# A two-layer decoder on eight cores: output weights loaded early, the context strand in seven steps, a new order of steps

## The chip, the cores and the metric

The kernel runs on the 8 cores of one Trainium2 chip, one sequence of 256 tokens on each core, with no traffic between the cores. The metric is the device time in microseconds (us) of the slowest core. Every instruction stream is written by hand in Bass, with semaphores between the engines.

## The reference, cut to what matters

Two decoder layers work on `x` (8 x 256 x 128, float32). The change touches the first block of the first layer, and a side computation of the second layer that needs only the context:

```
q, k, v = relu(x@Wq)*SCALE, relu(x@Wk), x@Wv      # 64 heads of 64, per token
out[i] = sum_d q[i,d] * sum_j k[j,d]*v[j,:]       # heads attend to heads, within one token
out = out / (q_norm + EPS);  x = layernorm(x + out.reshape(s, 4096) @ Wo + bo)
...                                               # cross attention, experts, delta rule
k_in = elu(ctx@Wk2)+1;  kv_in = k_in*(ctx@Wv2)    # second layer's cross attention
x = layernorm(x + (elu(x@Wq2)+1) * (kv_in + cumsum(kv_in)) / cumsum(k_in))
...                                               # second experts
```

`Wq`, `Wk`, `Wv` are 128 x 4096 and `Wo` is 4096 x 128, 2 MB each.

## The kernel before, in words

The tokens of a core are two tiles of 128 (t = 0, 1). Each part of the work is a **strand**, a generator on each engine that yields after each named step: F (front: keys, values, queries of the first attention), G0 and G1 (that attention's outputs for a tile, `g_*`), W0 and W1 (the product with `Wo`, `w_*`), X (the context strand, `x_*`), C0 and C1 (cross attention and first experts), D, S0, S1 (delta rule), T0, T1 (rest of the second layer). The string `ORDER` lists how many steps of which strand come next; `run()` walks it, so all engines issue their instructions in that one order, each engine strictly in its own sequence.

F has 33 uses of the front half of PSUM: 16 of keys (L335 on TensorE, summed by VectorE at L379), the first values, a sum over the halves, then q0, v1, q1, v2 to v7, q7 (L344). ScalarE drains the values (L360), VectorE the queries (L389). A use waits for the drain of its own banks.

G of a tile has five groups of tokens (`OUT_GROUPS`). TensorE fills a bank pair (L424). Groups 0, 2 and 4 are divided straight from PSUM by VectorE (L452, L453, L456). Groups 1 and 3 (`STAGED`) are copied by ScalarE to one staging buffer (L437), VectorE makes the reciprocals (L452, L453), GpSimd multiplies (L464), and only then can the buffer be used again. W waits for all five groups of its tile (`out_dve` at 3, `out_scaled` at 2), runs eight steps of products (L478), and after a copy by ScalarE (L496) a fold (L486) that leads to the first layernorm.

X has four steps: keys, values, prefix, prefix2. In the last, VectorE runs L596 to L610 (a scaling of small weights, the last elementwise parts of the prefix strand, two scans along the tokens, a reciprocal, two products, two copies, a negation); TensorE makes the product of two small weights (L561, L562) for it. ScalarE has two exponentials at L576 and L578, the second behind a wait for `small_loaded`, the last of the small inputs. The fourth step stands behind two of G0's groups.

The queue of SP issues the loads: keys' weights in eight parts, queries' and values' weights in four, small inputs between them, then `Wo` in four chunks (L1515), each of two DMAs of 512 KB that bring the same part to either half of the partitions, so 4 MB in all; each chunk over the place of queries' and values' weights that two more uses of each have freed (`front_filled` waits). f_w goes to the keys' weights' place after W0's products.

Of the kernel before, what the change touches and what calls it, by code (L numbers as in the profile page):

```python
# [73 lines left out]
W_CHUNKS = 4  # L74
KU = HA // 4
# [27 lines left out]
def staged_before(i):  # L103
# [8 lines left out]
    "W": ["wo"] * WO_SLOTS + ["fold", "norm"],  # L112
    "X": ["keys", "values", "prefix", "prefix2"],
    "C": ["turn", "query", "score0", "score1", "shift", "turned0", "turned1", "values", "unturn", "scale", "back", "norm", "norm2", "turn2"]
# [10 lines left out]
ORDER = """  # L125
    F:18 X:1 F:5 X:1 F:2 X:1 F:8 G0:2 X:1 G0:3 G1:1 W0:1 G1:1 W0:3 G1:2 W0:3 G1:1 W0:2 W1:2 W0:1 W1:1 C0:2 W1:1 C0:1
    W1:2 C0:1 W1:2 C0:1 W1:1 C0:1 C1:1 W1:1 C1:1 C0:1 C1:1 C0:1 C1:1 C0:1 C1:1 C0:3 C1:1 C0:2 C1:1 C0:2 C1:2 C0:1
    C1:1 C0:1 C1:2 C0:1 C1:1 C0:1 C1:1 C0:1 C1:1 C0:1 C1:2 C0:2 C1:1 C0:1 C1:3 C0:1 C1:5 C0:1 C1:1 D:2 S0:4 S1:1
    S0:2 S1:1 S0:1 S1:1 S0:2 S1:1 S0:1 S1:1 S0:2 S1:1 S0:1 S1:1 S0:1 S1:1 S0:2 S1:1 S0:1 S1:1 S0:1 S1:1 T0:1 S0:1
    S1:1 T0:1 S0:1 S1:2 T0:2 S1:1 T0:3 S1:1 T0:1 S1:1 T0:2 S1:1 T0:2 T1:1 S1:1 T0:1 S1:1 T1:1 T0:1 T1:1 T0:1 T1:1  # L130
    T0:2 T1:2 T0:1 T1:1 T0:1 T1:3 T0:2 T1:2 T0:1 T1:1 T0:1 T1:1 T0:1 T1:3 T0:1 T1:4 T0:1 T1:1 T0:1 T1:2 T0:1 T1:3
    T0:1 T1:2
"""
# [7 lines left out]
def build(nc, x, xT_in, ctxT_in, small, w_qkv, w_o, f_w, g_w, out):  # L141
    uses = f_uses()
    with ExitStack() as stack:
# [5 lines left out]
        wqkv_sb = sb("wqkv_sb", [P, 3, HA * HA])  # L149
        wo_sb = wqkv_sb[:, 1:3, :].rearrange("p w (j n) -> p (w j) n", n=P)  # L150
        f_sb = wqkv_sb[:, 0, :].rearrange("p (w n) -> p w n", w=2)
        wd_sb = sb("wd_sb", [P, 2, P])
# [316 lines left out]
        def w_pe(pe, t):  # L469
# [3 lines left out]
            for j in range(HA // 2):  # L473
                if t == 0 and j % (HA // 2 // W_CHUNKS) == 0:
                    pe.wait_ge(sem[f"qv_loaded{j // (HA // 2 // W_CHUNKS)}"], 16 + 32)
                for ch, jh in ((0, 0), (1, 1), (0, 1), (1, 0)):
                    rows = slice(ch * HALF, (ch + 1) * HALF)
                    mm = nc.tensor.matmul(double[jh * HALF:(jh + 1) * HALF, ch, 0:D], o_sb[rows, t, jh * (HA // 2) + j, :],  # L478
                                          wo_sb[rows, jh * (HA // 2) + j, :], start=(j == 0), stop=(j == HA // 2 - 1))
# [63 lines left out]
        def x_pe(pe):  # L543
# [6 lines left out]
            for t in range(NT):  # L550
# [12 lines left out]
                             stop=True).then_inc(sem["wd_psum"], 1)  # L563
            yield "prefix2"

        def x_act(act):
# [12 lines left out]
            yield "prefix"  # L579
            yield "prefix2"  # L580

        def x_dve(dve, chain):
# [908 lines left out]
        with nc.Block() as block:  # L1491
            @block.sync
            def _(sp):
# [156 lines left out]
```

## Time and profile before

| | |
|---|---|
| runs, us | 268.79, 270.55, 270.04 |
| median, us | 270.04 |
| profiled execution: its own time, us | 270.72 |
| its slowest core (core 2): span, us | 268.0 |
| spans of the 8 cores, us | 259.0 to 268.0 |
| busy on core 2, us: TensorE, VectorE, ScalarE, GpSimd | 207.2, 140.0, 73.4, 32.6 |

The span is from the first to the last instruction of a core in one profiled execution. All cores run the same instructions, so a difference between them is one of clock, of landing times or of a stall.

### The profile page before, as it was taken

To read this page: it belongs to the slowest core of one execution; us is meant where nothing else is said; L and a number is where in the kernel's file an instruction comes from. 1 tells how busy PE (TensorE), PEld (TensorE's weight loads), DVE (VectorE), ACT (ScalarE), POOL (GpSimd) and SP (SyncE) were. 2 spreads that over 40 slices of the span, in tenths; PEclk is the share of its full clock that TensorE was granted. 3 is DMA by queue.
4 is the path that set the end of the run, shared out by engine and by line. 5 is a ranking of instruction groups with operands and counts; after the bars stand their busy time and mean duration, and the time that the engine had idled before them with its cause. 6 is when DMAs were issued, how large, how long until landed. Compare 5 with 4: busy or idle time off the path is not lost.

```text
span 268.0 us, 7740 instructions; the slowest of 8 cores (259.0 to 268.0 us)
## 1 busy us (share of the span) xinstructions
PE 207.2 (77%) x3004; PEld 177.3 (66%) x3004; DVE 140.0 (52%) x391; ACT 73.4 (27%) x192; POOL 32.6 (12%) x42
## 2 busy tenths in 40 slices
PE   2999999935189898677989837498896778796962
PEld 2888989924189776555979725166795567685851
DVE  3672342342953336173135744757455457777683
ACT  1003323301102000333445405421311034454440
POOL 0000000001233400100000010235302120010000
PEclk9999999995559999795599955758999659999997
DMA  6999998760000350000006800000000000000000
GB/s 152 294 281 323 279 188 170 170 153 10 0 5 2 90 230 4 2 1 2 2 0 216 370 5 0 0 4 1 6 2 2 0 1 2 0 2 2 0 1 20
DMA packets 4995, 20.07 MB, mean 75 GB/s; under 512 B 480, under 2 KB 1376, under 8 KB 4576
## 3 DMA queue, kind: packets, MB, share of 16 engines
q1 hardware_dynamic: 4816, 19.45, 25.2%
q8 instruction: 24, 0.39, 0.6%
q10 hardware_dynamic: 144, 0.13, 0.2%
q14 instruction: 11, 0.09, 0.1%
HBM read 19.45 MB, written 0.13 MB: 73 GB/s over the span
## 4 chain that ended last, share of the span: by engine, by line
PE 56%; DVE 22%; issue 12%; ACT 4%; POOL 2%; DMA 1%; DVEq 1%; POOLq 0%; ACTq 0%
PE front L344 11%; PE front L335 6%; PE front L478 5%; DVE q_sb L1422 3%; PE front L424 2%; DVE q_sb L1428 2%; PE back L697 2%; PE back L715 1%; DMA x_inT<-in_xT 1%; PE front L697 1%; ACT q_sb L1345 1%; PE front L668 1%; PE front L715 1%; PE back L658 1%; PE front L640 1%
## 5 line engine op out<-in xcount | busy, mean ns | idle before, releaser
L344 PE MATMUL front<-x_inT,wqkv_sb 128*64 128x128 f32 x512 | 29.2, 274 | 0.0
L344 PEld LDWEIGHTS front<-x_inT,wqkv_sb 128*64 128x64 f32 x512 | 27.9, 137 | 1.5 <-issue 1.0
L1286 PE MATMUL back<-xT,v_sb 128*128 128x128 f32 x120 | 19.2, 299 | 3.1 <-DVE q_sb L1422 2.6
L389 DVE SCALAR_TENSOR_TENSOR q_sb<-front,ksum 128x1024 f32<-128x1024 f32 x8 | 9.8, 1225 | 20.6 <-PE front L344 20.6
L527 POOL TENSOR_TENSOR mv<-mv,mhalf 128x1 f32<-128x1 f32 x12 | 6.6, 548 | 113.9 <-DVE mv L523 113.9
L1286 PEld LDWEIGHTS back<-xT,v_sb 128*128 128x128 f32 x120 | 16.6, 207 | 4.6 <-issue 4.3
L335 PE MATMUL front<-x_inT,wqkv_sb 128*128 128x256 f32 x64 | 15.7, 411 | 5.0 <-DMA x_inT<-in_xT 5.0
L424 PE MATMUL front<-v_sb,q_sb 64*64 64x66 f32 x360 | 9.0, 264 | 13.5 <-DVE o_sb L456 6.1
L360 ACT ACTIVATE v_sb<-front 128x1024 f32<-128x1024 f32 x8 | 8.4, 1051 | 36.2 <-PE front L344 36.2
L335 PEld LDWEIGHTS front<-x_inT,wqkv_sb 128*128 128x128 f32 x64 | 13.3, 210 | 7.0 <-issue 5.0
L478 PE MATMUL front<-wqkv_sb,o_sb 64*64 64x128 f32 x512 | 17.2, 281 | 0.9 <-DVE o_sb L456 0.5
L424 PEld LDWEIGHTS front<-v_sb,q_sb 64*64 64x64 f32 x360 | 8.3, 176 | 14.4 <-issue 14.4
L478 PEld LDWEIGHTS front<-wqkv_sb,o_sb 64*64 64x64 f32 x512 | 14.9, 138 | 2.5 <-issue 2.2
L464 POOL TENSOR_TENSOR o_sb<-f_h,rnorm 128x896 f32<-128x896 f32 (+1 forms) x4 | 9.8, 2456 | 52.3 <-DVE rnorm L453 52.3
L1345 ACT ACTIVATE q_sb<-back,small_sb 128x128 f32<-128x128 f32 x30 | 9.3, 362 | 15.2 <-DVE q_sb L1428 10.4
L379 DVE SCALAR_TENSOR_TENSOR f_h<-front,f_h 128x512 f32<-128x512 f32 x15 | 10.4, 692 | 3.7 <-DVE f_h L379 2.1
L437 ACT ACTIVATE f_h<-front 128x924 f32<-128x924 f32 (+1 forms) x4 | 3.5, 886 | 29.3 <-PE front L424 22.3
L1304 PE MATMUL front<-v_sb,q_sb 128*128 128x128 f32 x40 | 6.9, 294 | 5.8 <-DVE q_sb L1428 5.3
L1422 DVE SCALAR_TENSOR_TENSOR q_sb<-back,small_sb,q_sb 128x128 f32<-128x128 f32 x30 | 9.1, 345 | 3.8 <-ACT q_sb L1345 3.0
L1224 POOL TENSOR_TENSOR wqkv_sb<-wqkv_sb,small_sb 128x256 f32<-128x256 f32 x12 | 9.6, 821 | 10.2 <-DVE wqkv_sb L1132 6.2
L1304 PEld LDWEIGHTS front<-v_sb,q_sb 128*128 128x128 f32 x40 | 5.2, 190 | 7.5 <-issue 7.3
L1428 DVE SCALAR_TENSOR_TENSOR q_sb<-q_sb 128x256 f32<-128x256 f32 x20 | 8.3, 419 | 0.1
(360 smaller groups left out, 416.7 us busy)
## 6 DMA issues: line engine op xcount, KB each, us to landing
wqkv_sb<-in_w_qkv SPq DMA_DIRECT2D x4, 1024.0 KB, 21.3
wqkv_sb<-in_w_o SPq DMA_DIRECT2D x8, 512.0 KB, 7.2
v_sb<-in_g_w SPq DMA_DIRECT2D x1, 3840.0 KB, 14.3
wqkv_sb<-in_w_qkv SPq DMA_DIRECT2D x8, 256.0 KB, 6.9
wqkv_sb<-in_f_w SPq DMA_DIRECT2D x1, 2048.0 KB, 8.0
small_sb<-in_small SPq DMA_DIRECT2D x1, 1519.0 KB, 21.3
small_sb<-in_small SPq DMA_DIRECT2D x1, 836.0 KB, 11.6
x_inT<-in_xT ACTq DMA_DIRECT2D x1, 128.0 KB, 3.7
```

Of the source, the lines that this page charges most:

```text
L335: mm = nc.tensor.matmul(fb[m % 4][:, k * S:(k + 1) * S], wqkv_sb[:, 0, (2 * m + k) * P:(2 * m + k + 1) * P], x_inT[:, :], start=True, stop ...
L344: mm = nc.tensor.matmul(double[half * HALF:(half + 1) * HALF, i // 4, (i % 4) * P:(i % 4 + 1) * P], wqkv_sb[:, w, (8 * m + i) * HA:(8 * m ...
L379: ins = nc.vector.scalar_tensor_tensor(acc, bank[:, :], 0.0, acc, ALU.max, ALU.add)
L389: ins = nc.vector.scalar_tensor_tensor(q_sb[:, :, 8 * m:8 * m + 8], double[:, :, :].rearrange("p b (i u) -> p u (b i)", u=P), 0.0, ksum[:, ...
L424: mm = nc.tensor.matmul(double[ch * HALF:(ch + 1) * HALF, h, k * VW:(k + 1) * VW], q_sb[rows, u, :], v_sb[rows, u, :], start=True, stop=True)
L464: nc.gpsimd.tensor_tensor(out_place(t, first, count), slots(stage, count)[:, :, :, 0:HA].rearrange("p h n j -> p j h n"), rnorm[:, t, i % ...
L478: mm = nc.tensor.matmul(double[jh * HALF:(jh + 1) * HALF, ch, 0:D], o_sb[rows, t, jh * (HA // 2) + j, :], wo_sb[rows, jh * (HA // 2) + j, ...
L1286: mm = nc.tensor.matmul(hidden_bank(t, e, w)[:, tile(kf)], g_sb[:, w, a:a + P], xT[:, tile(t)], start=True, stop=True)
L1304: mm = nc.tensor.matmul(bank[2 + place[0]][:, tile(place[1])], hs[:, t, j % 2, kf, :], g_sb[:, 2, a:a + P], start=(kf == 0 and j <= E), st ...
L1345: ins = nc.scalar.activation(h1s[:, t, e % 2, kf, :], hidden_bank(t, e, 0)[:, tile(kf)], ACT.Identity, bias=b1[:, n:n + 1], scale=0.5)
L1422: ins = nc.vector.scalar_tensor_tensor(h1s[:, t, e % 2, kf, :], hidden_bank(t, e, 1)[:, tile(kf)], b3[:, n:n + 1], h1s[:, t, e % 2, kf, :] ...
L1428: nc.vector.scalar_tensor_tensor(hs[:, t, j % 2], hs[:, t, j % 2], 1.0, h1s[:, t, j % 2], ALU.add, ALU.mult).then_inc(tsem["h_ready"][t], 1)
```

## The change

Four things are changed.

1. **`Wo`'s place and time.** Its first half (chunks 0 and 1, the first 16 of the 32 products of a tile) goes to the place of the keys' weights, as soon as all keys are filled. Chunks 2 and 3 go to the place of the first half of the queries' and values' weights, when uses 1 and 3 of both are done (before, chunk k waited for use 2k+1, so the last for use 7). f_w goes to the second half of that place, at the same moment as before.
2. **The semaphores** on which W0's products wait are named in `wo_loaded`.
3. **X has seven steps** instead of four: VectorE's part of prefix2 is cut in four. TensorE's product stays in the fourth step (prefix2). No instruction is added or removed.
4. **A new `ORDER`.** All seven steps of X stand in F: values and prefix behind q0, prefix2 and prefix3 behind q1, prefix4 behind q2, prefix5 behind q4. G1's first two groups stand before W0's first product, W1's first step before W0's fold, and W1 and C1 stand earlier with respect to C0; the rest of the string is new in small shifts.

```diff
-    "X": ["keys", "values", "prefix", "prefix2"],
+    "X": ["keys", "values", "prefix", "prefix2", "prefix3", "prefix4", "prefix5"],
...
-    F:18 X:1 F:5 X:1 F:2 X:1 F:8 G0:2 X:1 G0:3 G1:1 W0:1 G1:1 W0:3 G1:2 W0:3 G1:1 W0:2 W1:2 W0:1 W1:1 C0:2 W1:1 C0:1
-    W1:2 C0:1 W1:2 C0:1 W1:1 C0:1 C1:1 W1:1 C1:1 C0:1 C1:1 C0:1 C1:1 C0:1 C1:1 C0:3 C1:1 C0:2 C1:1 C0:2 C1:2 C0:1
...
+    F:18 X:1 F:1 X:2 F:2 X:2 F:2 X:1 F:4 X:1 F:6 G0:5 G1:2 W0:3 G1:2 W0:2 G1:1 W0:3 W1:1 W0:1 W1:3 C0:1 W1:1 W0:1
+    C0:1 W1:2 C0:1 W1:2 C0:1 W1:1 C1:1 C0:1 C1:1 C0:1 C1:1 C0:1 C1:1 C0:2 C1:1 C0:4 C1:1 C0:1 C1:1 C0:1 C1:1 C0:1
...
-        wo_sb = wqkv_sb[:, 1:3, :].rearrange("p w (j n) -> p (w j) n", n=P)
-        f_sb = wqkv_sb[:, 0, :].rearrange("p (w n) -> p w n", w=2)
+        wo_early = wqkv_sb[:, 0, :].rearrange("p (w j n) -> p w j n", w=2, n=P)
+        wo_later = wqkv_sb[:, 1:3, 0:HA * HA // 2].rearrange("p w (j n) -> p w j n", n=P)
+        f_sb = wqkv_sb[:, 1:3, HA * HA // 2:]
...
+        wo_loaded = ("wk_loaded2", "wk_loaded3", "qv_loaded0", "qv_loaded1")
...
-                    pe.wait_ge(sem[f"qv_loaded{j // (HA // 2 // W_CHUNKS)}"], 16 + 32)
+                    pe.wait_ge(sem[wo_loaded[j // (HA // 2 // W_CHUNKS)]], 16 + 32)
...
             chain(nc.vector.tensor_tensor(p_kv[:, :], bb[1][:, S:2 * S], p_t[:, :], ALU.mult))
+            yield "prefix2"
...
             chain(nc.vector.tensor_tensor_scan(p_ratio[:, :], ones, p_kv[:, :], 0.0, ALU.mult, ALU.add))
+            yield "prefix3"
             nc.vector.reciprocal(p_kp[:, :], p_kp[:, :])
+            yield "prefix4"
...
                 for k in range(W_CHUNKS):
-                    last = 2 * (k + 1) - 1
-                    sp.wait_ge(sem["front_filled"], max(uses.index(("q", last)), uses.index(("v", last))) + 1)
+                    if k == 0:
+                        sp.wait_ge(sem["front_filled"], KU)
+                    elif k >= W_CHUNKS // 2:
+                        last = 2 * (k - W_CHUNKS // 2 + 1) - 1
+                        sp.wait_ge(sem["front_filled"], max(uses.index(("q", last)), uses.index(("v", last))) + 1)
+                    home, at = (wo_early, wo_later)[k // (W_CHUNKS // 2)], k % (W_CHUNKS // 2) * n
```

## Rows read from the trace of the kernel before

**Rows 1.** Spans of two of the eight cores and their mean granted clock of TensorE.

```profile
core 2: 268.0 us, clock 0.860
core 4: 264.5 us, clock 0.878
```

**Rows 2.** Timeline of core 4, VectorE: start, duration, operation, idle before.

```profile
61.60 0.15 DVE L596 TENSOR_SCALAR small_sb<-small_sb 128x78 f32<-128x78 f32 x1
...
62.72 2.27 DVE L601 TENSOR_TENSOR_SCAN qpad<-one,qpad 128x256 f32<-128x256 f32 x1
64.91 0.66 DVE L602 TENSOR_TENSOR_SCAN p_ratio<-one,qpad 128x256 f32<-128x256 f32 x1
...
68.55 0.15 DVE L610 TENSOR_SCALAR neg_a<-neg_a 128x4 f32<-128x4 f32 x1
```

**Rows 3.** Timeline of core 4, TensorE matmuls (a product makes two records).

```profile
27.82 2.40 PE L344 MATMUL front<-x_inT,wqkv_sb 128*64 128x128 f32 x40
...
58.13 1.87 PE L424 MATMUL front<-v_sb,q_sb 64*64 64x66 f32 x112 [1.48 <-DVE q_sb L389]
59.94 0.49 PE L561 MATMUL back<-small_sb 128*128 128x128 f32 x2
60.36 0.43 PE L562 MATMUL back<-small_sb 128*64 128x128 f32 x2
61.17 1.64 PE L424 MATMUL front<-v_sb,q_sb 64*64 64x66 f32 x96 [0.38 <-DVE o_sb L456]
70.31 1.60 PE L424 MATMUL front<-v_sb,q_sb 64*64 64x66 f32 x48 [7.50 <-DVE o_sb L456]
...
73.97 1.10 PE L478 MATMUL front<-wqkv_sb,o_sb 64*64 64x128 f32 x32 [0.52 <-DVE o_sb L456]
...
75.68 2.88 PE L478 MATMUL front<-wqkv_sb,o_sb 64*64 64x128 f32 x96
78.30 0.91 PE L424 MATMUL back<-v_sb,q_sb 64*64 64x66 f32 x46
...
86.88 0.44 PE L486 MATMUL front<-osum,small_sb 128*64 128x128 f32 x4 [0.66 <-ACT osum L496]
```

**Rows 4.** Timeline of core 4, GpSimd.

```profile
61.83 2.60 POOL L464 TENSOR_TENSOR o_sb<-f_h,rnorm 128x896 f32<-128x896 f32 x1 [35.19 <-DVE rnorm L453]
70.72 2.29 POOL L464 TENSOR_TENSOR o_sb<-f_h,rnorm 128x768 f32<-128x768 f32 x1 [6.29 <-DVE rnorm L453]
```

**Rows 5.** Timeline of core 4, ScalarE.

```profile
60.13 0.94 ACT L437 ACTIVATE f_h<-front 128x924 f32<-128x924 f32 x1 [4.13 <-PE front L424]
64.52 0.83 ACT L437 ACTIVATE f_h<-front 128x792 f32<-128x792 f32 x1 [3.46 <-POOL o_sb L464]
```

**Rows 6.** Timeline of core 2, VectorE: one of eight drains of queries.

```profile
50.75 1.23 DVE L389 SCALAR_TENSOR_TENSOR q_sb<-front,ksum 128x1024 f32<-128x1024 f32 x1 [2.33 <-PE front L344]
```

**Rows 7.** Windows of core 4: stretch, busy of each engine, granted clock, DMA share, GB/s.

```profile
70.00:74.00 4.00, 3.17 (x108) 3.04 (x109) 2.12 (x8) 0.00 (x0) 2.29 (x1) 0.55 0.01 4
74.00:88.00 14.00, 11.75 (x485) 10.95 (x489) 5.20 (x14) 2.15 (x3) 4.94 (x2) 1.00 0.02 5
```

**Rows 8.** Timeline of core 2, TensorE matmuls.

```profile
55.68 1.74 PE L424 MATMUL front<-v_sb,q_sb 64*64 64x66 f32 x100 [1.48 <-DVE q_sb L389]
63.35 0.70 PE L424 MATMUL front<-v_sb,q_sb 64*64 64x66 f32 x12 [5.92 <-issue]
```

**Rows 9.** DMA queues of core 1, 50 to 60 us: instruction fetches.

```profile
q8 instruction: 1, 0.02, 0.7%
```

**Rows 10.** DMA queues of core 2, 60 to 64 us (from 50 to 60: none of q8).

```profile
q8 instruction: 1, 0.02, 1.9%
```

**Rows 11.** Timeline of core 2, SP's queue: small inputs, then all of Wo.

```profile
9.54 0.75 SPq L1507 DMA_DIRECT2D small_sb<-in_small  x1
...
31.06 24.40 SPq L1515 DMA_DIRECT2D wqkv_sb<-in_w_o  x8
```

**Rows 12.** DMA issues of core 4: KB each, median us to landing.

```profile
small_sb<-in_small SPq DMA_DIRECT2D x1, 1519.0 KB, 22.1
```

More of the change, by code:

```diff
@@ L125 @@
 ORDER = """
-    F:18 X:1 F:5 X:1 F:2 X:1 F:8 G0:2 X:1 G0:3 G1:1 W0:1 G1:1 W0:3 G1:2 W0:3 G1:1 W0:2 W1:2 W0:1 W1:1 C0:2 W1:1 C0:1
-    W1:2 C0:1 W1:2 C0:1 W1:1 C0:1 C1:1 W1:1 C1:1 C0:1 C1:1 C0:1 C1:1 C0:1 C1:1 C0:3 C1:1 C0:2 C1:1 C0:2 C1:2 C0:1
[L128 to L132, printed above, removed]
+    F:18 X:1 F:1 X:2 F:2 X:2 F:2 X:1 F:4 X:1 F:6 G0:5 G1:2 W0:3 G1:2 W0:2 G1:1 W0:3 W1:1 W0:1 W1:3 C0:1 W1:1 W0:1
+    C0:1 W1:2 C0:1 W1:2 C0:1 W1:1 C1:1 C0:1 C1:1 C0:1 C1:1 C0:1 C1:1 C0:2 C1:1 C0:4 C1:1 C0:1 C1:1 C0:1 C1:1 C0:1
+    C1:1 C0:1 C1:2 C0:1 C1:2 C0:2 C1:1 C0:1 C1:2 C0:1 C1:1 C0:2 C1:2 C0:1 C1:2 C0:1 C1:2 C0:1 C1:4 D:2 S0:4 S1:1
+    S0:2 S1:1 S0:1 S1:1 S0:3 S1:2 S0:1 S1:1 S0:2 S1:1 S0:2 S1:1 S0:1 S1:1 S0:1 S1:1 S0:1 S1:1 S0:1 T0:1 S1:1 T0:1
+    S0:1 S1:1 T0:1 S1:1 T0:1 S1:1 T0:2 S1:1 T0:1 S1:1 T0:2 S1:1 T0:3 S1:2 T0:1 T1:3 T0:2 T1:1 T0:2 T1:2 T0:1 T1:1
+    T0:1 T1:3 T0:2 T1:2 T0:1 T1:1 T0:1 T1:1 T0:1 T1:7 T0:1 T1:3 T0:1 T1:1 T0:1 T1:2 T0:1 T1:1 T0:1 T1:1
 """
@@ L478, in w_pe @@
                     mm = nc.tensor.matmul(double[jh * HALF:(jh + 1) * HALF, ch, 0:D], o_sb[rows, t, jh * (HA // 2) + j, :],
-                                          wo_sb[rows, jh * (HA // 2) + j, :], start=(j == 0), stop=(j == HA // 2 - 1))
+                                          (wo_early, wo_later)[j // (HA // 4)][rows, jh, j % (HA // 4), :], start=(j == 0), stop=(j == HA // 2 - 1))
                 if j + 1 == HA // 2:
@@ L563, in x_pe @@
                              stop=True).then_inc(sem["wd_psum"], 1)
-            yield "prefix2"
+            yield from STEPS["X"][3:]
         def x_act(act):
@@ L579, in x_act @@
             yield "prefix"
-            yield "prefix2"
+            yield from STEPS["X"][3:]
         def x_dve(dve, chain):
@@ L610, in x_dve @@
             nc.vector.tensor_scalar(neg_a[:, :], neg_a[:, :], -1.0, None, ALU.mult).then_inc(sem["setup_done"], 1)
-            yield "prefix2"
+            yield "prefix5"
         def x_pool(gps):
@@ L1508, in _ @@
                 n = HA // 2 // W_CHUNKS
-                by_part = wo_sb.rearrange("p (w j) n -> p w j n", w=2)
                 wo_by_part = w_o.rearrange("p (w j n) -> p w j n", w=2, n=P)
                 for k in range(W_CHUNKS):
-                    last = 2 * (k + 1) - 1
-                    sp.wait_ge(sem["front_filled"], max(uses.index(("q", last)), uses.index(("v", last))) + 1)
+                    if k == 0:
[4 more added lines that the diff above has]
+                    home, at = (wo_early, wo_later)[k // (W_CHUNKS // 2)], k % (W_CHUNKS // 2) * n
                     for ch in range(2):
-                        sp.dma_start(by_part[ch * HALF:(ch + 1) * HALF, :, k * n:(k + 1) * n, :],
-                                     wo_by_part[:, :, k * n:(k + 1) * n, :]).then_inc(sem[f"qv_loaded{k}"], 16)
+                        sp.dma_start(home[ch * HALF:(ch + 1) * HALF, :, at:at + n, :],
+                                     wo_by_part[:, :, k * n:(k + 1) * n, :]).then_inc(sem[wo_loaded[k]], 16)
                 sp.wait_ge(tsem["wo_filled"][0], 1)
```

## The prediction

> **What bounds the kernel now.** I read the cores first, then TensorE's timeline on the slowest core without an odd stall, then the other engines beside it. The time is that of core 2, at 268.0 us. Its own time was 270.72, so 2.72 us lie around the span, and this execution was 0.68 above the median of 270.04. The next core is core 4 at 264.5 [rows 1]. The two differ by something that is no work of the kernel, told further down, so the sum is made on core 4 and core 2's extra stands by itself.
>
> From the first landing to 56 us TensorE is without a pause: F is bound by it, and VectorE is idle for 2.33 us before each drain of queries, which takes 1.23 [rows 6]. Then comes the hole. TensorE fills G0's groups 0 and 1, the small product of X and groups 2 and 3, and then stands for 7.50 us until VectorE has divided group 2 [rows 3]. VectorE is not slow at that; it works at X's last step, from L596 at 61.60 to the end of L610 at 68.70, 7.1 us in which nobody waits for what it makes [rows 2]. All eight cores show this hole, of 6 to 7.5 us. The clock falls in it: 0.55 of full from 70 to 74, so mostly its lower level (1.2 of 2.4 GHz), and 1.00 after that [rows 7]. From 74 on TensorE is nearly full again until the fold at 86.88 [rows 3], which leads to the first layernorm and so to C0. After that the two tiles' chains alternate to the end; the chain of waits shows no second hole of this size.
>
> **The change, part by part.**
>
> *F gets longer.* The product L561/L562 moves from the hole into the stage that TensorE bounds. Its records run from 59.94 to 60.79, 0.85 us with the end of the pipe [rows 3]; among packed products some of that end is hidden, so I take 0.7 (0.5 to 0.9). On VectorE the pieces of X lie between drains of queries. What fits into 2.33 us costs nothing. One place doesn't fit: behind q1 stand L596 to L599 and both scans, 61.60 to 64.91 + 0.66 = 65.57, so 4.0 us [rows 2], against an idle of 2.33 plus the 0.7 by which the moved product delays q2. So q2's drain starts 1.0 late. TensorE feels that only at q3, a use later, whose banks need the drain: a use is 1.79 us (half of the 3.56 between the starts of two drains, 1.23 + 2.33), a drain 1.23, so 0.5 of it is slack, and 0.5 is left (0 to 1.0). The reciprocal and the tail are under 2.33 each and are hidden. F: **+1.2** (0.5 to 1.9). X's second exponential waits for the last small input in front of ScalarE's drain of v1, and TensorE's and VectorE's steps wait for it too. It is issued at 9.54 [rows 11] and lands 22.1 later, at 31.6, on core 4 [rows 12], the latest of the cores. q0 starts there at 27.82 [rows 3]; with 1.8 for it, 1.7 for the values and prefix steps (four and two matmuls, 0.64 and 1.06 in the chain of waits) and 1.8 for v1, v1 is filled at 33.1. The small input is there by then, and TensorE needs v1's banks 2.5 us later still.
>
> *G0 gets short.* From G0's first fill to W0's first product it is now 58.13 to 73.97, 15.8 us [rows 3]. Without X on VectorE the staging buffer sets the pace. GpSimd's first product ends at 61.83 + 2.60 = 64.43 [rows 4]; ScalarE copies group 3 from 64.52 to 65.35, as it does now [rows 5]; from the end of such a copy to GpSimd's start it was 61.83 - 61.07 = 0.76 for group 1 [rows 4, 5]; then 2.29 for group 3: 68.4. VectorE has group 3's reciprocals and group 4 to do after 65.35, some 2 us, and is through before that. W waits for both, so W0 starts at 68.5 instead of 73.97: **-5.4**. Should GpSimd be slower beside VectorE, which now works at the same time, the bound is 1 us later.
>
> *W0 gets denser.* From W0's start to the fold it is 12.9 us now. The work between them, at full clock: 256 records of L478 at 27.3 ns (96 in 75.68 to 78.30), 7.0 us; the last three groups of G1, 144 records at 15.2 ns (46 in 78.30 to 79.00), 2.2; and W1's first step, 0.9, which hides ScalarE's copy in front of the fold [rows 3]. With G1's first two groups ahead of W0, GpSimd starts on G1's group 1 before W0 and its two products are covered by W0's. That is 10.1, so **-2.7**, and W1 is one step further at that point.
>
> *Clock.* The 7.5 us hole goes, but three small ones come: 1.2 where the product stood, about 0.9 before group 4, and about 2.9 (with the first fill of G1 in it) before W0. If the clock stays up nothing is added. If it falls, it falls at W0's start, into packed work. Each us at the lower level there loses half a us. From 70.31, when matmuls start again, to 74 it was low for 3.7 us [rows 3, 7]; the same again in packed work costs 1.8. I take it at 7 in 10: **+1.2** (0 to 3.6, twice as long).
>
> At the fold: 1.2 - 5.4 - 2.7 + 1.2 = **-5.7**.
>
> *C.* W1's fold stands behind three steps of C0 instead of five, so C1 may start up to 3 us earlier than by the shift alone. What that is worth depends on how two chains share engines for 60 us, and the last strand is tile 1's. I take -0.3 (+2 to -3). *Wo's loads* cost core 4 nothing: nobody waits for them now, and they are not late after the change. Chunks 0 and 1 go onto SP's queue when the keys are filled, before 27.82 [rows 3] instead of from 31.06 on [rows 11], behind the queries' weights and the small input. *SP's queue*: only f_w and g_w stand behind Wo, and both are ready long before their readers. Core 4: 264.5 - 6.0 = 258.5.
>
> *Core 2.* It stops in the middle of G0's first fill, after 100 of 112 records, and goes on 5.92 us later, waiting for nothing that the profile knows [rows 8]. In that time its next block of instructions comes in: 16 KB on queue q8, after 60 us, with none between 50 and 60, where core 1 has one [rows 9, 10]. The last of Wo's eight DMAs is put down at 31.06 + 24.40 = 55.5 there [rows 11], just before. The new kernel waits for use 3 instead of use 7 with it, four pairs of 3.56 us earlier, so at the end of F nothing competes with the fetch. I take the stall away (-3.5, from 268.0 to core 4's 264.5). Here the Trainium skill speaks against me: DMA: Bandwidth & Descriptors, section "Queues, rings and completion order", says that an engine takes turns between the queues with work, a packet at a time. By that rule the 4 MB on SP's queue could not hold a fetch back for more than a packet, the late fetch has another cause, and the stall may well stay: 264.0 in place of 260.5, the first rival.
>
> **The sum.** 258.5 + 2.7 = 261.2 for an execution like the profiled one; less the 0.7 by which that was above the median, **260.5 us**.
>
> **Rivals.**
> 1. *A fetch still comes late on one core.* The row is 5.92 us. For it: I can't show that the data held it back. Against: it happened where the chunk was in flight, and only on the core whose F ended first. Time: core 2's 268.0 - 6.0 + 2.7 - 0.7 = 264.0. Chance 0.22.
> 2. *More is gained.* The clock stays up (-1.2), and tile 1 keeps most of its lead (-3): 256.3. Chance 0.14.
> 3. *It is given back later.* The new order is worse in C or S, or a low stretch of the clock that now lies in idle time lies in packed work two or three times: 7 of the 9.5 us go: 267.5, up to 269. Chance 0.08.
> 4. *Slower: Wo's early 2 MB hold fetches back inside F.* TensorE needs a new block every 7 us or so there, and the DMA engines would be full from 0 to about 45 us without a pause instead of from 0 to 33. If what befell core 2 once befell one core twice there, that is 2 x 5.92 on top of 260.5: 272.3. It decides when such stalls on one core reach 9.5 us; one alone gives rival 1 or a little more. Against it: before 33 us the engines are just as full, and no core's TensorE pauses there. Chance 0.05.
>
> The rest, 0.51, is the forecast, with 258 to 263 as its own range. I give 256.5 to 266.5: it holds the forecast, rival 1 and half of rival 2. A measurement of this kernel tells about 1% from no change. Faster by over 1% (under 267.3): 0.87; within: 0.08; slower: 0.05.
>
> **What the new profile would show.** Right: TensorE's longest wait before the fold under 3 us and for GpSimd or VectorE's group 4; L596 to L610 between the drains of queries, with F longer by about 1.2; G0's first fill to W0's first product 10.4; W0's start to the fold near 10 to 12; Wo landed before 50 us; no pause of 5 us for a fetch. Wrong: a wait of ScalarE for the small input in front of v1's drain; pauses in F; the clock low through W0; a gain at the fold of 6 that is no longer there at the end of C1.

## The result, and the profile after

The new kernel takes **266.12 us** (median of 4, 264.52 to 266.33; before 269.75 beside it), ratio **0.9869 (0.9827 to 0.9912)**. A second set on another chip, told below, gave 268.31 against 268.59, ratio 0.9974 (0.9933 to 1.0016). Forecast were 260.5 us and a ratio near 0.965. So the gain is 0 to 4 us where 9.5 were expected. Times here and below are medians of all runs of a kernel and ratios are of its fast runs alone, since in some runs of any kernel the cores of one die are slowed and the time is some per cent longer, as in two of the fourth experiment's four (274.04 and 273.86), for which only the other two times are given.

The cores of the profiled execution (its own time 266.12), to set beside [rows 1]:

```profile
core 2: 258.8 us, clock 0.888
core 3: 263.0 us, clock 0.897
core 4: 262.7 us, clock 0.878
```

The odd core is gone (core 2 is now one of the shorter ones), but core 4 gained 1.8 instead of 6.0. Its TensorE shows why. The timeline after, core 4 (start, duration, operation, records, idle before), to set beside [rows 3]:

```profile
22.11 1.97 PE L346 MATMUL front<-x_inT,wqkv_sb 128*64 128x128 f32 x32
...
34.43 6.20 PE L346 MATMUL front<-x_inT,wqkv_sb 128*64 128x128 f32 x105
40.91 7.24 PE L346 MATMUL front<-x_inT,wqkv_sb 128*64 128x128 f32 x124 [0.28 <-issue]
49.94 9.14 PE L346 MATMUL front<-x_inT,wqkv_sb 128*64 128x128 f32 x154 [1.79 <-issue]
60.55 1.63 PE L426 MATMUL front<-v_sb,q_sb 64*64 64x66 f32 x95 [1.48 <-DVE q_sb L391]
64.37 1.22 PE L426 MATMUL front<-v_sb,q_sb 64*64 64x66 f32 x65 [2.18 <-issue]
...
72.47 1.82 PE L426 MATMUL front<-v_sb,q_sb 64*64 64x66 f32 x56 [1.16 <-DVE o_sb L458]
74.03 3.57 PE L480 MATMUL front<-wqkv_sb,o_sb 64*64 64x128 f32 x96
...
80.68 0.77 PE L480 MATMUL front<-wqkv_sb,o_sb 64*64 64x128 f32 x20 [0.49 <-issue]
...
84.63 2.20 PE L480 MATMUL front<-wqkv_sb,o_sb 64*64 64x128 f32 x72 [0.84 <-issue]
86.76 0.44 PE L488 MATMUL front<-osum,small_sb 128*64 128x128 f32 x4
```

The 7.50 us wait for VectorE of [rows 3] is gone. In its place stand pauses marked "issue": TensorE waited for nothing that the profile knows, as core 2 did in [rows 8]. The fold is at 86.76 where it was at 86.88. F, from the first values to G0's first fill, went from 35.0 us (23.13 to 58.13, the first line below and [rows 3]) to 38.4 (22.11 to 60.55). Core 4 of before:

```profile
23.13 1.97 PE L344 MATMUL front<-x_inT,wqkv_sb 128*64 128x128 f32 x32
```

The pause of 2.18 us sits in the middle of G0 and delays all that follows. ScalarE's copies and GpSimd's products of core 4, to set beside [rows 4, 5], show it handed on:

```profile
64.96 0.94 ACT L439 ACTIVATE f_h<-front 128x924 f32<-128x924 f32 x1 [6.83 <-PE front L426]
69.38 0.83 ACT L439 ACTIVATE f_h<-front 128x792 f32<-128x792 f32 x1 [3.47 <-POOL o_sb L466]
```

```profile
66.67 2.61 POOL L466 TENSOR_TENSOR o_sb<-f_h,rnorm 128x896 f32<-128x896 f32 x1 [39.29 <-DVE rnorm L455]
71.03 2.29 POOL L466 TENSOR_TENSOR o_sb<-f_h,rnorm 128x768 f32<-128x768 f32 x1 [1.75 <-DVE rnorm L455]
```

From the first copy's end (65.90) on, the staging chain takes 7.4 us to the end of GpSimd's second product at 73.32, where 7.3 were forecast; it only started late. W0's first product follows at 74.03, 0.7 later, since the second fill of G1 (72.47, in the timeline above) stands ahead of it. Next, the DMA queues of core 4 from 61 to 74 us (packets, MB, share of the engines). Queue q8 brings TensorE's instructions in blocks of 16 KB, one packet each, called fetches below; q1 brings data:

```profile
q8 instruction: 4, 0.07, 2.2%
```

Four blocks of instructions in 13 us, with no line of q1, so no data, beside them. And from 28 to 38 us: first core 4 of before, then of after, where there is no q8 packet:

```profile
q1 hardware_dynamic: 606, 2.36, 74.2%
q8 instruction: 1, 0.02, 0.8%
```

```profile
q1 hardware_dynamic: 689, 2.69, 101.7%
```

X's work in F went as planned. VectorE of core 4, to set beside [rows 2]:

```profile
34.03 1.23 DVE L391 SCALAR_TENSOR_TENSOR q_sb<-front,ksum 128x1024 f32<-128x1024 f32 x1 [3.13 <-PE front L346]
...
36.32 0.69 DVE L604 TENSOR_TENSOR_SCAN qpad<-one,qpad 128x256 f32<-128x256 f32 x1
36.93 0.66 DVE L605 TENSOR_TENSOR_SCAN p_ratio<-one,qpad 128x256 f32<-128x256 f32 x1
38.31 1.22 DVE L391 SCALAR_TENSOR_TENSOR q_sb<-front,ksum 128x1024 f32<-128x1024 f32 x1 [0.71 <-PE front L346]
```

The drain of q2 is not late; VectorE even waits 0.71 us for it. One reason is that the first scan took 0.69 us where it took 2.27 in [rows 2] (why, is told at the end).

### The profile page after: what moved, and what is told of

Its sections match the earlier page's. It is cut to its first block, busy times and chain, and to the rows that moved or that the text cites. A ratio compares the mean times of both kernels' runs of the same rounds, so it can differ in the third digit from the quotient of the medians.

```text
span 262.7 us, 7739 instructions; the slowest of 8 cores (257.0 to 263.0 us)
## 1 busy us (share of the span) xinstructions
PE 207.3 (79%) x3004; PEld 178.4 (68%) x3004; DVE 137.8 (52%) x391; ACT 73.6 (28%) x192; POOL 32.6 (12%) x42
## 4 chain that ended last, share of the span: by engine, by line
PE 58%; DVE 18%; issue 12%; ACT 5%; POOL 3%; DMA 2%; DVEq 1%; POOLq 0%; ACTq 0%
PE front L346 11%; PE front L337 6%; PE front L480 6%; DVE q_sb L1427 3%; DVE q_sb L1433 2%; PE front L426 2%; DMA x_inT<-in_xT 2%; PE back L1291 2%; ACT q_sb L1350 1%; PE back L720 1%; PE back L702 1%; PE front L702 1%; DVE nmax L794 1%; PE front L720 1%; PE front L1309 1%
## 5 line engine op out<-in xcount | busy, mean ns | idle before, releaser
L346 PE MATMUL front<-x_inT,wqkv_sb 128*64 128x128 f32 x512 | 30.4, 274 | 2.1 <-issue 2.1
L346 PEld LDWEIGHTS front<-x_inT,wqkv_sb 128*64 128x64 f32 x512 | 28.5, 137 | 4.0 <-issue 3.6
L1291 PE MATMUL back<-xT,v_sb 128*128 128x128 f32 x120 | 20.4, 313 | 2.5 <-DVE q_sb L1427 2.3
L337 PE MATMUL front<-x_inT,wqkv_sb 128*128 128x256 f32 x64 | 16.6, 428 | 5.6 <-DMA x_inT<-in_xT 5.6
L1291 PEld LDWEIGHTS back<-xT,v_sb 128*128 128x128 f32 x120 | 17.7, 221 | 4.1 <-issue 3.8
L337 PEld LDWEIGHTS front<-x_inT,wqkv_sb 128*128 128x128 f32 x64 | 13.9, 219 | 7.9 <-issue 5.5
L1350 ACT ACTIVATE q_sb<-back,small_sb 128x128 f32<-128x128 f32 x30 | 9.3, 362 | 15.2 <-DVE q_sb L1433 9.3
L381 DVE SCALAR_TENSOR_TENSOR f_h<-front,f_h 128x512 f32<-128x512 f32 x15 | 10.4, 692 | 4.6 <-PE front L337 2.4
L1309 PE MATMUL front<-v_sb,q_sb 128*128 128x128 f32 x40 | 7.6, 318 | 5.2 <-DVE q_sb L1433 4.6
L1229 POOL TENSOR_TENSOR wqkv_sb<-wqkv_sb,small_sb 128x256 f32<-128x256 f32 x12 | 9.6, 817 | 10.6 <-DVE wqkv_sb L1137 5.6
L1309 PEld LDWEIGHTS front<-v_sb,q_sb 128*128 128x128 f32 x40 | 6.1, 217 | 6.4 <-issue 6.3
L1364 ACT ACTIVATE q_sb<-q_sb 128x256 f32<-128x256 f32 x20 | 8.1, 411 | 0.8 <-DVE q_sb L1427 0.8
## 6 DMA issues: line engine op xcount, KB each, us to landing
small_sb<-in_small SPq DMA_DIRECT2D x1, 836.0 KB, 12.3
```

The lines of the kernel that those rows point to most:

```text
L337: mm = nc.tensor.matmul(fb[m % 4][:, k * S:(k + 1) * S], wqkv_sb[:, 0, (2 * m + k) * P:(2 * m + k + 1) * P], x_inT[:, :], start=True, stop ...
L346: mm = nc.tensor.matmul(double[half * HALF:(half + 1) * HALF, i // 4, (i % 4) * P:(i % 4 + 1) * P], wqkv_sb[:, w, (8 * m + i) * HA:(8 * m ...
L381: ins = nc.vector.scalar_tensor_tensor(acc, bank[:, :], 0.0, acc, ALU.max, ALU.add)
L1229: nc.gpsimd.tensor_tensor(d_Bm[:, t, l % 2], d_L[:, t], c("levels")[:, half(l)].unsqueeze(1).to_broadcast([P, HD, HALF]), ALU.mult).then_i ...
L1291: mm = nc.tensor.matmul(hidden_bank(t, e, w)[:, tile(kf)], g_sb[:, w, a:a + P], xT[:, tile(t)], start=True, stop=True)
L1309: mm = nc.tensor.matmul(bank[2 + place[0]][:, tile(place[1])], hs[:, t, j % 2, kf, :], g_sb[:, 2, a:a + P], start=(kf == 0 and j <= E), st ...
```

## The experiments

Four measures are taken from each profiled execution and given as the median of its 8 cores: F (first values to the last query product), G (G0's first fill to W0's first product), W (from there to the fold), and the rest after the fold. "Pauses" is TensorE's idle time inside F. Each row is read off TensorE's timeline as shown for core 4; before and after for comparison. One profiled execution stands behind each row, and the cores within it differ by up to 6 us in the rest:

```
kernel               F     pauses in F   G (range)          W     first values to fold   rest
before              33.5      0          15.8 (-22.3)      13.2          64.0           176.0
after               37.6   1.5 to 4.3    13.0 (10.6-13.5)  12.9          64.4           175.1
e1_x_only           33.9   0   to 0.2    10.9 (10.6-12.5)  13.9          60.5           177.2
e2_wo_only          36.5   1.3 to 3.1    18.0 (17.7-18.3)  13.2          69.3           175.9
e3_wo_later         33.9   0   to 0.2    12.4 (11.7-13.5)  13.1          61.2           175.2
e4_wide             37.9   1.5 to 2.6    12.8 (10.6-13.5)  11.3          62.8           172.1
e5_one_early        33.9   0   to 1.9    12.6 (12.0-13.3)  13.3          61.4           175.0
e6_g_wide           36.8   0.1 to 3.7    10.6 (10.5-10.9)  10.3          59.0           175.3
e7_both_orders      33.9   0   to 0.1    11.3 (10.6-11.9)  15.2          62.2           175.4
e8_after_again      37.3   1.7 to 3.7    11.6 (10.6-12.9)  12.8          64.1           175.1
e9_all_at_once      33.9   0             20.3 (19.5-20.8)  13.7          69.5           176.8
e10_one_in_flight   34.4   0   to 2.0    16.0 (14.4-17.1)  13.6          65.2           174.6
e11_both_again      33.9   0             11.3 (10.6-11.9)  15.2          61.9           175.0
```

Times are of three sets of runs on three chips: experiments 1 to 4 (before 268.9), 5 to 8 (before 268.59), 9 to 11 (before 267.33). Compare times within a set, and ratios between sets.

**1. X alone moved.** The kernel before with X's seven steps in F; all else as it was.

```diff
-    F:18 X:1 F:5 X:1 F:2 X:1 F:8 G0:2 X:1 G0:3 G1:1 ...
+    F:18 X:1 F:1 X:2 F:2 X:2 F:2 X:1 F:4 X:1 F:6 G0:5 G1:1 ...
```

> The kernel before with one part of the change: X's last step is moved into F in the pieces and places of the changed kernel; Wo's loads and the rest of the order stay as before. Theory A (fetches of TensorE's instructions bound F, G and W; each comes 2.5 to 2.9 us after its packet starts, and is held back by data in flight): G0's first fill to W0's first product falls from 15.8 to 12 to 13 us, with a pause of TensorE of 1 to 2 us for no reason that the profile shows inside G0; the fold comes 2 to 3 us earlier than before on most cores, and the time is 1 to 4 us under the kernel before. Theory B (my prediction's working: only the staging buffer sets G0's pace): 10.4 us there, the time 5 to 6 us under the kernel before.

Measured: 265.25 us, ratio 0.9893 (0.9842 to 0.9944). X's move alone lengthens F by 0.4, shortens G by 4.9, and brings the fold 3.5 us earlier. The ratio can't be told from the whole change's (0.9869 (0.9827 to 0.9912)): X alone gained about as much. On G the second theory was right on most cores (10.9 on the median, near its 10.4; 12.4 and 12.5 on cores 2 and 6, with a pause of 2.75 and 2.86 us); on the time, 3.6 us less, the first was, as W is 0.7 and the rest 1.2 longer.

**2. Wo early, X left in G0, the order of before.** The edit is shown against the new kernel; the rest of `ORDER` is that of before, too.

```diff
-    F:18 X:1 F:1 X:2 F:2 X:2 F:2 X:1 F:4 X:1 F:6 G0:5 ...
+    F:18 X:1 F:5 X:1 F:2 X:1 F:8 G0:2 X:4 G0:3 ...
```

> The kernel before with the other part: Wo goes early to its new places, X stays in one piece (as four steps in a row) between G0's groups, the order is the old one. Theory A: pauses of TensorE inside F of 1.5 to 4 us in all on every core, as in the changed kernel, so the fold is 1.5 to 4 us later than before on most cores; no core has the 5.9 us pause at the start of G0, so the slowest core's time is between 2 us under and 3 us over the kernel before. Theory B: no pauses in F; about 3.5 us under the kernel before, from the slowest core's pause alone.

Measured: 272.93 us, ratio 1.0201 (1.0122 to 1.0279): slower, with pauses in F on every core. The pauses are those of the first theory; the fold is 5.3 us later, more than its 1.5 to 4. G, with the same instructions as before, is 2.2 longer: the hole stays, and TensorE now also stops in G0's first fill after 100 of 112 records (1.59 us on core 3).

**3. The new kernel with Wo at the old times**, but in the new places.

```diff
-                    if k == 0:
-                        sp.wait_ge(sem["front_filled"], KU)
-                    elif k >= W_CHUNKS // 2:
-                        last = 2 * (k - W_CHUNKS // 2 + 1) - 1
-                        sp.wait_ge(...)
+                    last = 2 * (k + 1) - 1
+                    sp.wait_ge(...)
```

> The changed kernel with Wo loaded into the new places but at the old times (chunk k waits for use 2k+1 of queries and values). Theory A (data in flight holds the fetches back): the pauses inside F go from 1.5 to 4.3 us down to under 1 us; G0 starts at 57.5 to 59 us; the time is 1.5 to 3 us under the changed kernel, unless one core pays for the last chunk with a long pause at the start of G0 as core 2 did before. Theory C (the pauses in F come from the order of X's steps or from their place in the instruction stream): they stay, and the time is that of the changed kernel within 1 us.

Measured: 264.82 us, ratio 0.9848 (0.9788 to 0.9908). Only the moment at which the data is put down differs from the new kernel, and F's pauses go with it; the fold comes 3.2 us earlier. By the time alone the two aren't told apart: the ratio of the new kernel in its first set, 0.9869 (0.9827 to 0.9912), overlaps. TensorE of core 4:

```profile
33.07 21.55 PE L346 MATMUL front<-x_inT,wqkv_sb 128*64 128x128 f32 x383
56.10 1.88 PE L426 MATMUL front<-v_sb,q_sb 64*64 64x66 f32 x112 [1.48 <-DVE q_sb L391]
...
64.01 1.25 PE L426 MATMUL front<-v_sb,q_sb 64*64 64x66 f32 x33 [1.64 <-issue]
...
76.07 0.77 PE L480 MATMUL front<-wqkv_sb,o_sb 64*64 64x128 f32 x20 [1.55 <-issue]
```

383 records without a break, where the new kernel's stretch of F breaks twice. The pauses in G and W stay.

**4. W with half as many instructions, each twice as wide**, on the new kernel. Half of the attention's outputs (`o_sb`) are left out of the product.

```diff
+                    if j % 2 == 0:
+                        continue
...
-                    mm = nc.tensor.matmul(double[..., 0:D], o_sb[rows, t, jh * (HA // 2) + j, :], <one j of Wo>, ...)
+                    mm = nc.tensor.matmul(double[..., 0:2 * D], o_sb[rows, t, jh * (HA // 2) + j, :], <two j of Wo>, ...)
```

> The changed kernel with W's products in half as many instructions of twice the width: each takes the weights of one j and streams two j's of Wo, so half of the weights of o are left out and the first block's output is another; TensorE streams as many columns as before. Theory A (one block of instructions per 3.5 us or more bounds W): W0's start to the fold falls from 12.7 by 3 us or more, and the same again for W1 where it is packed; the time is 4 us or more under the changed kernel. Theory D (the array's columns bound W, 27 ns for a record): W0's start to the fold stays within 1 us of 12.7, and so does the time.

Measured: 261.04 and 260.0 us, ratio 0.9732 (0.9641 to 0.9823). W is 1.6 us shorter and the rest, which holds W1, 3.0, though as many columns are streamed. So part of a stage of products is the price of its instructions, though less than the first theory's 3 us in W.

**5. One chunk of Wo early**, the others at uses 3, 5 and 7.

```diff
-                    elif k >= W_CHUNKS // 2:
-                        last = 2 * (k - W_CHUNKS // 2 + 1) - 1
+                    else:
+                        last = 2 * (k + 1) - 1
```

> The new kernel, with only the first of Wo's four chunks (1 MB) loaded when the keys are filled; chunks 1, 2 and 3 wait for uses 3, 5 and 7 of queries and values. Theory A (TensorE's instruction fetches are late while Wo's data is in flight, and the longer the queue of data the later): between the new kernel (2 MB at once behind the keys, pauses of 1.5 to 4.3 us in F) and the version with all of Wo at the old times (none): 0 to 1.5 us of pauses on each core, F 34 to 35.5 us, first values to fold 61 to 62.5, time 0 to 1 us under the new kernel's. Rival (the pauses come from what stands in the keys' place or from the new order, not from how much is in flight): pauses as in the new kernel, 1.5 us and more on every core.

Measured: 265.1 us, ratio 0.9868 (0.9808 to 0.9928). No pause in F on seven cores, 1.9 us on one. So in this place 1 MB behind the keys is nearly harmless and 2 MB is not.

**6. G with 4 instructions instead of 7** (3 instead of 6), the same columns, on the new kernel. Every second token's own query is left out, its neighbour's stands in its place.

```diff
-                for k in range(count):
+                for k in range(0, count, 2):
...
-                        mm = nc.tensor.matmul(double[..., h, k * VW:(k + 1) * VW], q_sb[rows, u, :], v_sb[rows, u, :], ...)
+                        mm = nc.tensor.matmul(double[..., h, k * VW:min(k + 2, count) * VW],
+                                              q_sb[rows, u, :], v_sb[rows, u:u + min(2, count - k), :], ...)
```

> The new kernel, with G's products (first attention's outputs) in 4 instructions instead of 7 (3 instead of 6): each streams two tokens' values, so the columns and all written places are the same, but every second token's output is made with its neighbour's query (that part of the computation is changed). Theory A (in G TensorE uses up its 16 KB blocks of instructions faster than they are fetched): the pauses in G go, G0's first fill to W0's first product falls from 13.2 to the 10.4 to 11 of the forecast on all cores, W0 to fold falls by about 1 more (three groups of G1 lie in it), F stays at 37 to 38 with its pauses; time 3 to 4 us under the new kernel's, about 262.5. Rival (GpSimd and the staging buffer, or the columns, set G's length): G stays at 13 and the time within 1 us of the new kernel's.

Measured: 263.07 us, ratio 0.9834 (0.9759 to 0.991). G is 10.6 and W 10.3 us: what the forecast had for both (10.4 and 10.1). F still has its pauses. TensorE of core 4:

```profile
58.20 1.96 PE L346 MATMUL front<-x_inT,wqkv_sb 128*64 128x128 f32 x31 [0.83 <-issue]
61.64 1.82 PE L426 MATMUL front<-v_sb,q_sb 64*64 64x132 f32 x64 [1.48 <-DVE q_sb L391]
64.65 1.58 PE L426 MATMUL front<-v_sb,q_sb 64*64 64x132 f32 x48 [1.19 <-DVE o_sb L458]
...
71.08 1.03 PE L426 MATMUL front<-v_sb,q_sb 64*64 64x132 f32 x32 [1.98 <-DVE o_sb L458]
72.26 2.85 PE L480 MATMUL front<-wqkv_sb,o_sb 64*64 64x128 f32 x96
...
78.67 3.76 PE L480 MATMUL front<-wqkv_sb,o_sb 64*64 64x128 f32 x128
82.36 0.44 PE L488 MATMUL front<-osum,small_sb 128*64 128x128 f32 x4
```

Not one "issue" from G0's first fill to the fold on this core. What is left there are waits for VectorE's divisions, 1.98 us the longest.

**7. Wo at the old times, one group of G1 ahead of W0** instead of two (on the third experiment).

```diff
-    ... G0:5 G1:2 W0:3 G1:2 W0:2 G1:1 W0:3 W1:1 W0:1 W1:3 C0:1 W1:1 W0:1
+    ... G0:5 G1:1 W0:1 G1:1 W0:3 G1:2 W0:3 G1:1 W0:1 W1:1 W0:1 W1:3 C0:1 W1:1 W0:1
```

> Wo's loads at the old times (all in the new places), the new order, but only one group of G1 instead of two ahead of W0's first product, as in the version that moved X alone. Theory A (the second group's fill, 96 products, costs a fetch in G and is not hidden any more by GpSimd): G0's first fill to W0's first product 10.6 to 12 instead of 11.7 to 13.5, W0 to fold 13.5 to 14, sum of both 0 to 0.7 us shorter than with two groups; rest after the fold 175.2 as with the new order's tail; time 264.5, within 0.7 of the version with two groups. Rival (two groups ahead of W0 feed GpSimd early and shorten W): 1 us longer to the fold.

Measured: 262.58 us, ratio 0.9779 (0.9722 to 0.9835). G 1.1 us shorter but W 2.1 longer, so the fold is 1.0 later than in the third: on the fold the rival was right. The time is not longer, though; between the two orders the ratios overlap, and nothing is decided.

**8. The new kernel again**, unchanged, beside 5 to 7.

> The new kernel itself once more, beside the others on one chip, so that differences of 1 us between versions can be read. Expected 266 us, ratio to the kernel before 0.985 to 0.99, pauses of 1.5 to 4.3 us in F on every core, and 1 to 1.5 us above the version that has Wo at the old times.

Measured: 268.31 us (12 runs), ratio 0.9974 (0.9933 to 1.0016): no difference that can be measured. The stages are close to those of the first profile, F's pauses too; G is 11.6 where it was 13.0. Beside it the fifth and seventh are some 3 and 5.5 us shorter. The fifth differs only in when three of the four chunks are put down, and its ratio lies just apart (0.9868 (0.9808 to 0.9928) against 0.9974 (0.9933 to 1.0016)): of all pairs this one shows the cost of Wo's early load most directly in the time. Why this chip shows less gain than the first is open. The median core's span fell by 1.4 us there (262.7 to 261.3), the longest core's, which is the metric, not at all (266.0 in both).

**9. All four chunks put down together**, when use 7 is done (on the third experiment).

```diff
-                    last = 2 * (k + 1) - 1
+                    last = 2 * W_CHUNKS - 1
```

> The version with Wo at the old times (no pauses in F), but all four chunks (4 MB) are put down together when the last one was: when use 7 of queries and values is done, 53 to 56 us. Nothing reads Wo before W0's first product at 68 to 70. Theory A1 (a fetch waits behind all the data put down before it): the fetch that came at 61.4 comes when the 4 MB are through, at 200 to 280 GB/s 15 to 20 us later, so at 69 to 75; TensorE stands in G0's first two groups or just behind them for 8 to 12 us on every core, W0 starts at 80 to 85, time 8 to 12 us above the 264.8. Theory A2 (the engines take turns, a packet at a time, so that a fetch is only slowed by a busy engine): fetches at most 2 us later, no pause over 3 us; W0 waits for the last chunk's landing, at about 72 to 75, and the time is 3 to 5 us above.

Measured: 271.88 us, ratio 1.0159 (1.0098 to 1.0219). Core 2's long pause of before [rows 8] now stands on all eight cores, twice. TensorE of core 3, and its queues from 64 to 73 us:

```profile
62.77 0.46 PE L426 MATMUL front<-v_sb,q_sb 64*64 64x66 f32 x14 [1.14 <-DVE o_sb L458]
66.27 1.25 PE L426 MATMUL front<-v_sb,q_sb 64*64 64x66 f32 x33 [3.04 <-issue]
...
69.45 1.37 PE L426 MATMUL front<-v_sb,q_sb 64*64 64x66 f32 x36 [0.28 <-DVE o_sb L458]
75.93 0.81 PE L426 MATMUL front<-v_sb,q_sb 64*64 64x66 f32 x19 [5.11 <-issue]
```

```profile
q1 hardware_dynamic: 534, 1.95, 102.6%
```

No fetch for over 9 us. The starts of q8's packets, and MB of q1's data that had started before each (summed from the packet records):

```
e9, core 3:      54.34 / 8.68    63.51 / 9.72    73.12 / 11.72    78.13 / 12.65
e9, core 6:      54.63 / 8.68    65.12 / 10.30   74.42 / 12.20    78.82 / 12.68
after, core 3:   26.95 / 6.49    39.24 / 9.32    48.34 / 11.21    55.42 / 12.50
before, core 2:  39.24 / 9.46    48.42 / 10.67   60.82 / 12.68    64.78 / 12.68
```

Neither theory had the size. A fetch does not wait for everything put down before it: the last of Wo's eight DMAs was put down by 62.4 us on every core, and when the second fetch started (72.6 to 74.6) 0.5 to 1.0 MB of them had still to come. And it is held far longer than by one of the profile's data packets, which are 4 KB. When a fetch is asked for stands in no row. With data always waiting, the second fetch comes 9.1 to 9.6 us and 1.9 to 2.0 MB after the first on all eight cores; where no data is in flight (in G of the new kernel) they are about 4 us apart.

**10. One chunk of Wo in flight at a time.** The new kernel, but each chunk is put down when the one before has landed.

```diff
+                    if k:
+                        sp.wait_ge(sem[wo_loaded[k - 1]], 16 + 32)
```

> The new kernel, but each of Wo's chunks 1, 2 and 3 is put down only when the one before has landed. The engines stay as busy from 22 us to about 52 us, but no more than 1 MB of Wo stands before a fetch. Theory A1 (a fetch waits behind the data put down before it): F's pauses fall from 1.5 to 4.3 us on every core to 0 to 2, on some cores, F 34 to 35.5 us, first values to fold 61 to 62.5, time 2 to 3 us under the new kernel's beside it in the last job (268.3), so 265 to 266. Theory A2 (it is the engines' busy share that slows a fetch): pauses and time as in the new kernel, within 1 us.

Measured: 267.61 us (12 runs), ratio 1.0019 (0.9981 to 1.0056). F's pauses fell as the first theory had it (none over 0.6 us on seven cores), the time didn't. But this does not refute the second theory, for the DMA engines did not stay busy as meant. Windows of core 3, here and in the new kernel (DMA share last but one):

```profile
40.00:45.00 5.00, 5.00 (x95) 4.95 (x93) 2.29 (x2) 2.02 (x2) 0.00 (x0) 1.00 0.19 58
50.00:55.00 5.00, 4.71 (x85) 4.46 (x82) 1.30 (x2) 1.91 (x2) 0.00 (x0) 1.00 0.25 45
```

```profile
40.00:45.00 5.00, 3.65 (x64) 3.41 (x64) 2.56 (x2) 1.05 (x1) 0.00 (x0) 1.00 1.02 220
50.00:55.00 5.00, 3.77 (x66) 3.71 (x68) 1.22 (x1) 0.27 (x2) 0.00 (x0) 1.00 0.84 189
```

Whether it is the amount in front of a fetch that holds it, or how long the engines are full without a break, stays open. Each chunk now starts late, the last is put down at about 63 us (SP's row of core 3 ends at 21.69 + 41.34), and it is in flight in G. TensorE of core 3:

```profile
63.38 1.48 PE L426 MATMUL front<-v_sb,q_sb 64*64 64x66 f32 x65 [3.83 <-issue]
...
70.72 1.25 PE L426 MATMUL front<-v_sb,q_sb 64*64 64x66 f32 x33 [2.90 <-issue]
```

The stall moved from F into G, where a block is used up faster (15.2 ns a record instead of some 56), and G went to 16.0.

**11. The seventh again**, unchanged.

> The version with Wo at the old times and one group of G1 ahead of W0's first product, once more, as it was the fastest that computes the reference. Expected 262.5 to 264, ratio to the kernel before 0.975 to 0.985, without pauses in F, first values to fold about 62.

Measured: 262.64 us, ratio 0.9816 (0.9777 to 0.9854). It beats the kernel before, and the new one (beside which it stood at 262.58 against 268.31).

## Why the prediction was wrong

The range (256.5 to 266.5) held 266.12 by 0.4 us, but not the second set's 268.31; the forecast's own range (258 to 263) held neither. That the first was inside is luck: F's loss was not in the sum. By its steps:

- **The hole, right.** VectorE's X was what G0 waited for, and its move removes the wait [rows 2, 3]; the first experiment shows it alone, worth 3.5 us at the fold.
- **"Wo's loads cost core 4 nothing": the step that failed.** F was to get 1.2 longer; it got 4.1 longer (37.6 against 33.5), of which X is 0.4 (experiments 1 and 3), so X's own term of 1.2 was too high. The other 3.7 go when Wo is put down at the old times (third experiment): they are fetches held back by Wo's data. Core by core 1.5 to 4.3 us are the pauses themselves; 0.7 to 1.1 more come with them, of a kind not shown, and 2.0 and 2.3 on cores 1 and 6, where a stretch of low clock followed. It is rival 4's mechanism, at pauses of 0.3 to 2.6 us on every core instead of 5.92 on one. It was given 0.05 because "before 33 us the engines are just as full, and no core's TensorE pauses there". A pause is the wrong sign to look for: a late fetch stops TensorE only when the instructions already there run out. A block lasts about 7 us in F; on core 2 of before the fetches at 23.85 and 33.94 are already 10.1 apart, without a pause. In the new kernel two came 12.3 us apart on core 3 (26.95 and 39.24), with pauses.
- **G0 -5.4: mis-sized, -2.8.** The forecast's staging chain is right where no fetch is late in G0's first fill: 10.6 on cores 1 and 6, 10.6 on the median core in the sixth, and -4.9 with X alone moved. Elsewhere TensorE stops after 95 of 112 records, and the chain starts about 2 us late. The second group of G1 ahead of W0, which the sum had as free, costs G another 1.1 (seventh against third) and gives 2.1 back in W.
- **W0 -2.7: mis-sized, -0.3.** At least part of it has the same cause: W is 10.3 in the sixth, where W's own products are unchanged. The sum priced records by their own duration (15.2 and 27.3 ns) and their fetches at nothing. From G0's first fill to the fold the new kernel has 368 + 256 + 144 records and 32 of W1's first step, 800 in all. Where TensorE is without a pause, 126 and 127 records start between two fetches (ninth experiment, core 6, fetches at 40.59, 47.57 and 54.63), so 800 are some 6.3 blocks. In this stretch of the new kernel fetches start 3.3 to 5.6 us apart, 4.1 in the mean of all cores, which gives 25.6. Measured 25.9, forecast 20.5. The spacing is read from the stretch itself, so this describes it and proves no limit: on core 4 of before q8's packets start at 71.6, 75.4, 78.8, 82.4 and 86.1, 3.4 to 3.8 apart, while TensorE is dense, and the shortest stretch of any core with all 800 records took 22.6 (core 2 of the eighth). How much of the 29 us closing the hole can win at best is open; no core with these instructions reached the forecast's 8.
- **Clock +1.2: right in kind on core 4.** It is low through G0's end and W0's start (row below, 65 to 76 us: 0.53), and 96 records took 3.57 us where they took 2.88 before. Cores 0 and 2 show the same (0.53 and 0.56); core 3 has no low stretch before 103 us. What it costs overall was not separated.

```profile
65.00:76.00 11.00, 8.93 (x290) 8.44 (x284) 5.08 (x15) 2.67 (x3) 4.90 (x2) 0.53 0.02 4
```

- **Core 2's pause: the cause right, the gain not shown.** It was a fetch behind the last chunk, as the ninth experiment, which makes it at will on all cores, bears out. It is gone, but it is as absent from all 32 cores of the first, third, seventh and eleventh, where the last chunk comes as late as before. It is rare there, so its absence from one execution may be luck. The rule weighed there, the Trainium skill's DMA: Bandwidth & Descriptors, "Queues, rings and completion order" (an engine takes turns between its queues, a packet at a time), would have let each fetch in after a packet. In the ninth, fetches are 1.9 to 2.0 MB apart, some 30 of the profile's 4 KB data packets on each of the 16 engines, so with those packets it does not hold. The page's packet is a bundle, typically 9 to 17 descriptors and at most 64, and no row here shows where one ends, so against that rule the runs decide nothing. But I used the held fetch for core 2 alone and not for F, where 2 MB of Wo now lie in front of the fetches at once.
- **C -0.3**: the rest went from 176.0 to 175.1, less than the cores differ among themselves (173.1 to 177.1 after).

At the fold -5.7 was forecast; the median of the cores gives +0.4, counted from the first values. In the two profiled executions the longest core went from 268.0 to 263.0, mostly by the odd core's pause, and the rest got 0.9 us shorter. What the 3.6 us of the first set's medians consist of is not shown.

## What to carry to other kernels

TensorE's instructions are data too. Here a block held about 128 records, so count the blocks of a stage, and look at the spacing of its fetches (never under 3.2 us from G0's first fill to the fold, in any of these kernels) before putting a dense stage at less. In this kernel bulk loads did least harm in pieces of 1 MB with gaps, in a stage where a block lasts long, and most ahead of a stage of many short products; early is not free, even when nobody waits for the data. When a profile marks "issue" on TensorE, look at the instruction queue before anything else.

## What the runs showed of the hardware

- Where a pause of over 2 us marked "issue" ended, TensorE's first record came 2.2 to 3.1 us after the start of a q8 packet, with data in flight or without; nearly all of these packets take 0.9 to 1.5.
- Held fetches can cost clock as well. On core 1 of the new kernel F's packed products ran at 0.57 right behind a pause of 2.3 us. Core 6 shows the same, but on core 0 nothing of the kind followed a pause of 2.57 us (core 1's windows, busy times, granted clock, DMA share, GB/s):

```profile
40.00:50.00 10.00, 7.71 (x138) 7.36 (x136) 4.08 (x8) 2.41 (x3) 0.00 (x0) 1.00 1.03 235
50.00:54.00 4.00, 4.00 (x48) 4.00 (x44) 1.22 (x1) 0.00 (x0) 0.00 (x0) 0.57 0.87 213
```

- VectorE's scan doesn't go ahead beside GpSimd's product. It takes 0.69 us alone; beside it the scan ends 0.54 to 0.56 us after the product on all eight cores of the kernel before and of the second experiment. It started 0.9 us after the product on all of them. Core 3 of the latter, GpSimd and VectorE (65.16 + 2.59 = 67.75; 66.04 + 2.25 = 68.29):

```profile
65.16 2.59 POOL L467 TENSOR_TENSOR o_sb<-f_h,rnorm 128x896 f32<-128x896 f32 x1 [38.99 <-DVE rnorm L456]
```

```profile
65.51 0.42 DVE L602 TENSOR_TENSOR qpad<-back,qpad 128x256 f32<-128x256 f32 x1
66.04 2.25 DVE L605 TENSOR_TENSOR_SCAN qpad<-one,qpad 128x256 f32<-128x256 f32 x1
```

So 1.6 of the 7.1 us for which VectorE seemed to work in the hole were a wait for GpSimd, and the forecast's 4.0 us for X's piece behind q1 were 1.6 too long for the same reason. The Trainium skill's SBUF — State Buffer, section "SBUF: two separate sides", says that GpSimd and a VectorE operation with two inputs in SBUF share a pair of ports as an exclusive lock: whichever starts first has it for its whole instruction. The trace agrees: the product, which reads SBUF, started first, and the scan ended only behind it. L602's product, which reads one operand from PSUM (`back`), took its usual 0.42 us beside the same instruction.
